# Prologue of a decoder layer: the order of its loads and masks, and the engines that prepare its input

## What was changed

`xp` is loaded behind `Tz`, and `Wf` by ScalarE's queue behind the stores of the kernel, of which ScalarE issues two of four. The shift by 32 is three VectorE copies in place of two DMAs. The sum of the weights stands ahead of the masks on VectorE, its product ahead of the convolution on TensorE. ScalarE makes the masks of chunks 2 and 3 straight from PSUM; VectorE keeps chunks 0 and 1. GpSimd clears two blocks of rows earlier and leaves `xp` alone: VectorE doubles it in the residual's addition, and a product of a row of ones with the bias goes into PSUM ahead of each `W_out` product.

```diff
...
@@ -156,6 +156,11 @@
             "sc_ready hm_ready ht_done hq_ready dn_done s3_ready")
         var3, rstd3, y_ready = sems("var3 rstd3 y_ready")
         out_dma = [sem(f"out_dma{i}") for i in range(2)]
+        def store_kernel(eng, c):
+            eng.dma_start(kpad[c:c + 1, (L - 1) * 32:].rearrange("a (q n) -> (a q) n", q=8),
+                          KS[32 * c:32 * c + 8, :, :].rearrange("q r d -> q (r d)")).then_inc(kp_dma, 16)
         block = ctx.enter_context(nc.Block())
...
@@ -176,26 +181,14 @@
                              ctxT[:, 1024 * c:1024 * c + 1024]).then_inc(ld_ctx[c], 16)
             sp.wait_ge(const_set, 1)
             sp.dma_start(kpad[:, 0:(L - 1) * 32], zrow[:, :]).then_inc(kz_dma, 16)
-            sp.dma_start(Wf[:, :, :], wfn).then_inc(ld_f, 16)
-            sp.dma_start(xp[:, :, :], xprm).then_inc(ld_xp, 16)
-            def shift(half):
-                sp.wait_ge(z_ready, 4)
-                s = slice(64 * half, 64 * half + 64)
-                sp.dma_start(U[0:T - L, 1, s, :], U[L:T, 0, s, :]).then_inc(u_dma, 16)
             sp.wait_ge(ks_ready, 1)
             sp.wait_ge(kz_dma, 16)
-            for c in range(4):
-                sp.dma_start(kpad[c:c + 1, (L - 1) * 32:].rearrange("a (q n) -> (a q) n", q=8),
-                             KS[32 * c:32 * c + 8, :, :].rearrange("q r d -> q (r d)")).then_inc(kp_dma, 16)
-            shift(0)
+            for c in range(2):
+                store_kernel(sp, c)
             sp.wait_ge(kp_dma, 16 * 4)
             sp.dma_start(Tz[:, :, :, :].rearrange("p c r d -> p c (r d)"),
                          bass.AP(kpad.tensor, 0, [[32, 128], [KROWS * 32, 4], [1, L * 32]])).then_inc(tz_dma, 16)
-            shift(1)
+            sp.dma_start(xp[:, :, :], xprm).then_inc(ld_xp, 16)
             sp.dma_start(mk8[:, :], mask).then_inc(ld_mask, 16)
             for n in range(PAIRS):
...
@@ -225,6 +218,14 @@
             signal(g.memset(ones[:, :], 1.0), const_set, 3)
+            def clear_rows(k):
+                i, a, b = ((1, 96, 128), (2, 64, 128), (3, 64, 128), (3, 32, 64))[k]
+                signal(g.memset(U[a:b, i, :, :], 0.0), u_zero, k + 1)
+            clear_rows(0)
+            clear_rows(1)
             def norm_terms(i, s, var, mv, ve, rs, ready):
                 pool.wait_ge(var, i + 1)
                 did(g.tensor_scalar(ve[:, s], mv[:, s, 1], LN_EPS, None, ALU.add))
...
@@ -233,16 +234,8 @@
             for i in range(4):
                 norm_terms(i, slice(4 * i, 4 * i + 4), var0, mv0, ve0, rs0, rstd0)
-            for k, (i, a, b) in enumerate(((1, 96, 128), (2, 64, 128), (3, 64, 128), (3, 32, 64))):
-                signal(g.memset(U[a:b, i, :, :], 0.0), u_zero, k + 1)
-            pool.wait_ge(ld_xp, 16)
-            pool.wait_ge(ld_rows, 16)
-            for i in range(4):
-                s = slice(4 * i, 4 * i + 4)
-                did(g.tensor_tensor(xp[:, s, :], xp[:, s, :], xp[:, s, :], ALU.add))
-                signal(g.tensor_tensor(xp[:, s, :], xp[:, s, :],
-                                       boutB.unsqueeze(1).to_broadcast([128, 4, D]), ALU.add), xb_ready, i + 1)
+            clear_rows(2)
+            clear_rows(3)
             for p in range(2):
                 signal(g.memset(vx[:, p, :, :], 0.0), vx_set, 2 * p + 1)
                 v32 = vx[:, p, :, 0:H * 32].rearrange("p b (h c) -> p b h c", c=32)
...
@@ -313,8 +306,13 @@
             def keys_evac(c):
                 act.wait_ge(k_proj, c + 1)
-                a.activation(KT[:, 4 * c:4 * c + 4, :], PB[c % 2][:, :].rearrange("p (b t) -> p b t", b=4),
-                             ACT.Copy).then_inc(k_ready, 1)
+                keys = PB[c % 2][:, :].rearrange("p (b t) -> p b t", b=4)
+                if c < 2:
+                    a.activation(KT[:, 4 * c:4 * c + 4, :], keys, ACT.Copy).then_inc(k_ready, 1)
+                else:
+                    for m in range(4):
+                        ins = a.activation(KM[:, m, 4 * c:4 * c + 4, :], keys, ACT.Copy, scale=rowmask[:, m:m + 1])
+                    ins.then_inc(k_ready, 1)
                 act.wait_ge(v_proj, c + 1)
                 a.activation(Vc[:, 4 * c:4 * c + 4, :], PB[3 - c % 2][:, :].rearrange("p (b d) -> p b d", b=4),
                              ACT.Copy).then_inc(vc_ready, 1)
...
@@ -329,12 +327,17 @@
             standardise(xin, 1, range(4, 8), nb0_ready, rs0, nb0, xhat_ready)
             act.wait_ge(k_done, 1)
             a.activation(KS[0:104, :, :], PB[2][0:104, :].rearrange("p (r d) -> p r d", d=32), ACT.Copy).then_inc(ks_ready, 1)
+            act.wait_ge(ks_ready, 1)
+            act.wait_ge(kz_dma, 16)
+            for c in range(2, 4):
+                store_kernel(act, c)
+            act.dma_start(Wf[:, :, :], wfn).then_inc(ld_f, 16)
             keys_evac(0)
             shift(0, 2)
             shift(0, 3)
             shift(1, 2)
             shift(1, 3)
+            act.wait_ge(ld_rmask, 16)
             for c in range(1, 4):
                 keys_evac(c)
...
@@ -539,16 +542,18 @@
                                                  in1=betaB, op0=ALU.mult, op1=ALU.add)
                 ins.then_inc(z_ready, 1)
+            dve.wait_ge(z_ready, 4)
+            for q in range(3):
+                v.tensor_copy(U[L * q:L * q + L, 1, :, :], U[L * q + L:L * q + 2 * L, 0, :, :]).then_inc(u_dve, 1)
+            dve.wait_ge(ld_f, 16)
+            v.tensor_reduce(wsum[:, :], Wf[:, :, :], AX.X, ALU.add, apply_absolute_value=True).then_inc(wsum_ready, 1)
             dve.wait_ge(ld_rmask, 16)
-            for c in range(4):
+            for c in range(2):
                 dve.wait_ge(k_ready, c + 1)
                 for m in range(4):
                     ins = v.tensor_scalar(KM[:, m, 4 * c:4 * c + 4, :], KT[:, 4 * c:4 * c + 4, :],
                                           rowmask[:, m:m + 1], None, ALU.mult)
                 ins.then_inc(km_ready, 1)
-            dve.wait_ge(ld_f, 16)
-            v.tensor_reduce(wsum[:, :], Wf[:, :, :], AX.X, ALU.add, apply_absolute_value=True).then_inc(wsum_ready, 1)
             dve.wait_ge(wsum_done, 1)
             v.tensor_scalar(mw[:, :], PB[3][:, 0:3], 1.0 / (D * INNER), QMIN, ALU.mult, ALU.max).then_inc(mw_ready, 1)
...
@@ -571,9 +576,10 @@
                 bs = GROUPS[i]
                 s = slice(bs[0], bs[-1] + 1)
                 dve.wait_ge(wout_done, i + 1)
-                dve.wait_ge(xb_ready, bs[-1] // 4 + 1)
-                v.tensor_tensor(x1[:, s, :], xp[:, s, :], PB[W_BANK[i]][:, 0:128 * len(bs)]
-                                .rearrange("p (b e) -> p b e", e=D), ALU.add).then_inc(s1_ready, 1)
+                dve.wait_ge(ld_xp, 16)
+                v.scalar_tensor_tensor(out=x1[:, s, :], in0=xp[:, s, :], scalar=2.0,
+                                       in1=PB[W_BANK[i]][:, 0:128 * len(bs)].rearrange("p (b e) -> p b e", e=D),
+                                       op0=ALU.mult, op1=ALU.add).then_inc(s1_ready, 1)
                 dve.wait_ge(s1_ready, i + 1)
                 stats(x1, st1, mv1, bs, var1)
...
@@ -762,23 +768,23 @@
                     ins = mm(PB[3 - c % 2][:, 128 * b:128 * b + 128], ctxs[:, c, 128 * b:128 * b + 128], Wv)
                 ins.then_inc(v_proj, 1)
-            pe.wait_ge(u_dma, 16 * 2)
+            pe.wait_ge(wsum_ready, 1)
+            pe.wait_ge(const_set, 3)
+            pe.wait_ge(vc_ready, 3)
+            mm(PB[3][:, 0:3], ones[:, :], wsum[:, :]).then_inc(wsum_done, 1)
+            pe.wait_ge(u_dve, 3)
             pe.wait_ge(u_act, 4)
             pe.wait_ge(u_zero, 4)
             pe.wait_ge(tz_dma, 16)
             for c in range(32):
-                if c == 16:
-                    pe.wait_ge(wsum_ready, 1)
-                    pe.wait_ge(const_set, 3)
-                    pe.wait_ge(vc_ready, 4)
-                    mm(PB[3][:, 0:3], ones[:, :], wsum[:, :]).then_inc(wsum_done, 1)
                 for j in range(4):
                     ins = mm(PA[32 * j:32 * j + 32, 64 * c:64 * c + 64].rearrange("p (b i) -> p i b", i=NL),
                              Tz[:, j, :, c], U[:, :, 32 * j + c, :])
             ins.then_inc(conv_done, 1)
             pe.wait_ge(k_ready, 4)
+            pe.wait_ge(vc_ready, 4)
             pe.wait_ge(mw_ready, 1)
+            pe.wait_ge(ld_rows, 16)
             def out_weights(i):
                 pe.wait_ge(yT_ready, GROUPS[i][-1] // 4 + 1)
...
@@ -786,7 +792,9 @@
                     pe.wait_ge(s1_ready, 4)
                 for b in GROUPS[i]:
                     o = 128 * (b - GROUPS[i][0])
-                    ins = mm(PB[W_BANK[i]][:, o:o + 128], yT[:, b, :, :].rearrange("p i r -> p (i r)"), Wout)
+                    bank = PB[W_BANK[i]][:, o:o + 128]
+                    mm(bank, ones[0:1, :], boutB[0:1, :], stop=False)
+                    ins = mm(bank, yT[:, b, :, :].rearrange("p i r -> p (i r)"), Wout, start=False)
                 ins.then_inc(wout_done, 1)
             def x1_turn(i):
...
@@ -821,7 +829,7 @@
                 if b >= 1:
```

(8 more changed lines are left out.)

## The computation

```python
def layer(x, ctx, mask, ...):                      # x, ctx: 16 x 128 x 128, f32
    # 1: diagonal state-space layer (a causal convolution over time, per channel)
    xn = (x - mu) / sqrt(var + 1e-5) * ln_gamma + ln_beta
    dA, dB = exp(-exp(log_A) * dt[:, None]), B_param * dt[:, None]     # dt = exp(log_dt), 64 states
    h = dA * h + dB * u;  y = sum_n(C_param * h) + D_param * u         # scan over 128 steps
    x = layernorm(x + (x + y @ W_out.T + b_out))
    # 2: cross attention, 16 heads of 8; q from x, k and v from ctx
    x = layernorm(x + masked_softmax(clip(q @ k.T / sqrt(8), -50, 50), mask) @ v @ W_o.T)
    # 3: ternary feed-forward, inner width 512; weights scaled by 1 / mean(|w|) and rounded to -1, 0, 1
    x = layernorm(x + bitlinear(silu(bitlinear(x, w_gate)) * bitlinear(x, w_up), w_down))
```

## Baseline

| what | value |
|---|---|
| time, median of 3 runs | 178.5 us |
| the profiled execution's own time / its span | 177.34 / 175.6 us |
| busy: TensorE, VectorE, ScalarE, GpSimd | 112.2, 133.0, 104.6, 70.6 us |
| VectorE busy in 27 to 40 us | 12.55 of 13 us |
| TensorE busy in 27 to 40 us, granted clock | 6.94 us, 0.56 |
| granted clock in 40 to 48 us | 0.50 |
| DMA busy share in 10 to 20 us | 0.71 |
| GB/s moved by DMA in 10 to 16.25 / to 17.5 / to 21.25 us | 378 to 433 / 157 / 20 to 31 |
| end of VectorE's last step of the unshifted input | 20.24 us |
| a ScalarE evacuation of keys or values, 128x512 | 0.57 to 0.60 us |

### Its profile

How to read it: one execution, slowest core, us unless ns; L and a number is a source line. 1 busy time by engine, 2 the same in 40 slices (tenths; PEclk the granted TensorE clock), 3 DMA queues, 4 the chain that set the end, 5 groups by cost and what they waited for, 6 DMA issues and landing times.

```text
span 175.6 us, 4845 instructions
## 1 busy us (share of the span) xinstructions
PE 112.2 (64%) x1895; PEld 83.4 (47%) x1898; DVE 133.0 (76%) x380; ACT 104.6 (60%) x201; POOL 70.6 (40%) x111
## 2 busy tenths in 40 slices
PE   0060976449855559799999979886634866666450
PEld 0050654438734446576767757664413433333230
DVE  6899988996795433356877778779479899999941
ACT  3890396000065555586666865765665999998540
POOL 3279999960166100204132331311220055555552
PEclk9999997555599786999999999999995899999965
DMA  3798299100000000000000000000000000000001
GB/s 86 246 401 335 51 290 287 55 0 4 0 0 2 4 0 4 0 4 0 4 4 6 0 4 0 4 4 0 2 4 0 0 32 30 30 30 27 14 23 60
DMA packets 3807, 8.97 MB, mean 51 GB/s; under 512 B 677, under 2 KB 1830, under 8 KB 3658
## 3 DMA queue, kind: packets, MB, share of 16 engines
q1 hardware_dynamic: 3786, 8.67, 14.3%
HBM read 6.75 MB, written 1.13 MB: 45 GB/s over the span
## 4 chain that ended last, share of the span: by engine, by line
PE 32%; DVE 30%; ACT 22%; issue 12%; POOL 2%; ACTq 0%; DVEq 0%; POOLq 0%
PE PA L739 15%; PE PB L739 12%; ACT Tz L359 9%; DVE KM L546 6%; DVE sm L682 5%; DVE U L674 4%; DVE st L486 3%; DVE U L695 2%; ACT U L326 2%; ACT x L311 2%; PE PB L929 2%; ACT X L306 2%; PE PB L863 1%; ACT U L366 1%; ACT P L304 1%
## 5 line engine op out<-in xcount | busy, mean ns | idle before, releaser
L359 ACT ACTIVATE Tz<-PA 128x1024 f32<-128x1024 f32 x32 | 32.7, 1028 | 18.8 <-PE PA L739 18.8
L594 DVE TENSOR_SCALAR Tz<-Tz 128x1024 f32<-128x1024 f32 x32 | 22.3, 696 | 18.5 <-ACT Tz L359 18.5
L739 PE MATMUL PA<-QT,KM 32*128 32x128 f32 x512 | 19.8, 293 | 6.4 <-ACT Tz L359 6.4
L739 PEld LDWEIGHTS PA<-QT,KM 32*128 32x128 f32 x512 | 17.0, 195 | 9.8 <-issue 9.8
L311 ACT ACTIVATE x<-x,nb,rs 128x128 f32<-128x128 f32 x20 | 8.8, 514 | 17.9 <-POOL nb L269 17.9
L929 PE MATMUL PB<-Ws,U 128*128 128x128 f32 x64 | 10.8, 304 | 13.1 <-ACT U L435 13.1
L256 POOL COPY vx<-Vc 128x128 f32<-128x128 f32 x16 | 5.9, 371 | 31.9 <-PE PB L739 31.3
L739 PE MATMUL PB<-Tz,vx 128*32 128x128 f32 x512 | 18.1, 285 | 0.0
L546 DVE TENSOR_SCALAR KM<-KT,rowmask 128x512 f32<-128x512 f32 x16 | 16.0, 1068 | 1.7 <-ACT KT L316 1.7
L739 PEld LDWEIGHTS PB<-Tz,vx 128*32 128x32 f32 x512 | 13.6, 113 | 3.7 <-issue 2.5
L929 PEld LDWEIGHTS PB<-Ws,U 128*128 128x128 f32 x64 | 7.4, 151 | 16.3 <-ACT U L435 16.3
(11 more groups left out here) (105 smaller groups left out, 272.8 us busy)
## 6 DMA issues: line engine op xcount, KB each, us to landing
Tz<-kpad SPq DMA_DIRECT2D x1, 2048.0 KB, 11.5
x<-xrev SPq DMA_DIRECT2D x4, 256.0 KB, 4.7
x1T<-ctxT SPq DMA_DIRECT2D x2, 512.0 KB, 7.8
xp<-xprm SPq DMA_DIRECT2D x1, 1024.0 KB, 11.3
out<-U SPq DMA_DIRECT2D x8, 128.0 KB, 1.9
Wf<-wfn SPq DMA_DIRECT2D x1, 768.0 KB, 9.0
U<-U SPq DMA_DIRECT2D x2, 384.0 KB, 7.6
Ws<-heads_w SPq DMA_DIRECT2D x1, 384.0 KB, 7.1
```

Of the source, the lines that this page charges most:

```text
L359: a.activation(Eb[:, u % 4, :], PA[:, 1024 * (u % 2):1024 * (u % 2) + 1024], ACT.Exp, scale=float(DH) ** -0.5).then_inc(exped, 1)
L594: v.tensor_scalar(Eb[:, u % 4, :], Eb[:, u % 4, :], E50, EM50, ALU.min, ALU.max).then_inc(clipped, 1)
L739: return t.matmul(o, l, r, start=start, stop=stop)
```

## Forecast, written ahead of the run

It took VectorE's masks, the weight sum and the convolution's second half as the bound, with transfers landing near 33 us behind. 178.5 - 7.1 (earlier convolution end) + 2.3 (bias products) = 173.7 us, range 171.0 to 176.6.

## On the chip

Change in run time: +3.5%.

The changed kernel took 184.56 us, the median of 4 runs (183.17 to 185.59), against 178.2 us before (177.68 to 179.01): a ratio of 1.0348, 95% interval 1.0266 to 1.0429. The forecast was 173.7 us, so it missed in direction.

A forecast was written before the change was run, and what follows sets the result against it.

The forecast's parts named there:

- The bias products: 16 products ahead of the output products, eight before the first transposes, four before the first query; 0.48 us each, 2.3 charged.
- The overlap: Around the output products: other work hides part of the 16 added products' time, so only 2.3 us is charged.
- The prologue: Up to the convolution's end: masks and weight sum shortened, convolution starts near 29.3 and ends at 36.7, 7.1 us gained.
- The stall in the kernel powers: TensorE's 4.48 us standstill mid kernel powers, read as instruction fetching behind data; moving 1.8 MB ends it some 4 us sooner.
- The Toeplitz load: Transfer of the convolution's matrix: starts near 17 us, takes 11.5 us or less, lands by 28.5.
- The sum: Whole kernel: 178.5 less 7.1 gained plus 2.3 given back, 173.7 us.
- strongest way to a slower kernel: Stall stays, Toeplitz matrix lands at 32.5, convolution gains 4.0, bias costs 4.3: 178.8 us; slower overall given 0.05.

## Looking back

### Why the prediction was wrong

The main cause: the 16 one-row bias products, put between the output products, cost 15.4 us (184.56 us with them, 169.17 without). It is not the extra work: the same 16 products taken from 128 rows gave 170.92 us. It is the alternation of one-row with 128-row products, and the half clock that came with it.

- **The bias products (wrong, and it turned the sign).** The prediction charged 2.3 us net for them; they cost 15.4. It priced a product at 0.48 us, from a row in which four 128-row products at half clock took 1.91 us from the first start to the last end. That row's neighbours were products of their own shape. Alternating, every product, the 16 output products too, started 0.39 to 0.42 us after the one before at full clock, against 0.22 when all have 128 rows: about 0.19 us of pause at each change, in both directions. At half clock the time from start to start was 0.72 us, about 0.3 above the 0.43 of output products that follow one another (in the kernel before they start at 45.30, 45.73, 46.16 and 46.58 us). With the same one-row columns in 5 wide products, and so a third of the changes, the loss fell to 5.5 us. Only products of 1 and of 128 rows were tried; what other numbers of rows would cost is open.
- **The clock (not foreseen).** With one-row products in the stage the granted clock went to 0.50 from 38 to 66 us, though TensorE was busy 24.83 of those 28 us; without them, or with 128 rows, it was 0.97 over the stage. An estimate from these times from start to start: 32 products x (0.41 - 0.22) = 6 us are pauses at full clock, and some 26 products x (0.72 - 0.41) = 8 us the half clock. Whether the pauses or the few rows drew the clock down is open; no run parts the two.
- **The overlap (wrong).** Of 16 x 0.48 = 7.7 us the prediction charged 2.3 and left the rest to overlap. Some room there was: without bias products TensorE did the first eight output products in 2.02 us and then stood for 2.71 us ahead of the first transposes. But the eight pairs took 9.73 us, far over it. The kernel places eight pairs ahead of the first transposes, four ahead of the first query product and four ahead of the third transposes, TensorE ran them in that order, and the chain went through all of them, in blocks of 9.73, 6.64 and 7.01 us.
- **The prologue (right in kind, too small).** Masks and weight sums off the chain were to bring 7.1 us; the convolution ended 9.3 us sooner, at 34.52 us. It started at 28.43, forecast 29.3, released by ScalarE's evacuation of chunk 2, as forecast. It then ran at full clock, 6.03 us in place of 7.3, which was not forecast and is in part luck: with the same prologue and no bias products it was at half clock until 33.4 us and ended at 35.38. About half of the gain comes with the bias taken from GpSimd: in the kernel before with that alone the convolution ended at 39.40 us, 4.5 sooner, as VectorE's last twelve masks took 6.81 us in place of 10.89. Without bias products the kernel is 9.0 us faster than before (178.14 us in the same comparison, ratio 0.9475).
- **The stall in the kernel powers (half right).** TensorE stood still in the middle of the kernel powers, read as instruction fetching behind data transfers; taking 1.8 MB of loads from that stretch was to end it 4 us sooner. It shortened from 4.48 to 2.06 us, and TensorE resumed at 14.87 in place of 17.27 us. In the kernel before the end of the stall met the end of the transfers; in the kernel after no packet of data moved from 13 us on, so full queues are not all of it. The traces list instruction packets by themselves. In both kernels one of 16 KB and then one of 8 KB came around the stall, in 14 to 15 and 16.5 to 17 us in the kernel before, in 12 to 12.5 and 13.5 to 14 us in the kernel after, and TensorE resumed 0.4 and 0.9 us after the second had landed. That supports the reading; but these packets do not name their engine, so it is not shown. The Toeplitz load was issued at 18.26 us, forecast near 17, but took 9.7 us in place of 11.5 and so landed at about 28.0, forecast by 28.5.
- **The sum.** The prediction's strongest way to a slower kernel was 0.3 us slower, with a prologue that fails. The real one had a prologue better than forecast and a stage behind it that doubled.

The Trainium skill, "TensorEngine Tiling (Array Packing)", section "Key Properties", says that a change of tiling mode drains TensorE. If a product of one row counts as another mode than one of 128, the trace agrees, with about 0.19 us of pause at each change at full clock; taking the same bias from 128 rows removed it.

### What to carry to other kernels

Price a small product by its neighbours: ahead of planning with a row of a product's duration, look whether the products around it have the same number of rows, since here every change between 1 and 128 cost a pause of about 0.19 us at full clock, and the clock fell to half behind the first of them. A bias that goes into PSUM by a product is better taken from all 128 rows (ones of 1/128 against a bias that stands on every partition): 170.92 us against 184.56, and 1.75 above leaving it out. And judge a bundle by its stages, since a prologue that gained 9 us was hidden here by one of its parts.

### What was not expected of the hardware

TensorE can look busy and be at half its clock for long: 24.83 of 28 us busy at a granted 0.50. That VectorE's masks would be faster without GpSimd beside them was forecast, but not how much: the masks, 128x512 in f32, took 1.07 us each on average in the kernel before and 0.48 us in the kernel after, with GpSimd idle between 26 and 30 us. Not all of GpSimd's work matters alike. In the kernel before, the ten masks that ran beside its additions or its long memsets took 1.18 to 2.11 us, the other six, four of them beside its copies, 0.47 to 0.51. The kernel after, groups of instructions between 20 and 66 us (busy us, mean ns):

```profile
L314 ACT ACTIVATE KM<-PB,rowmask 128x512 f32<-128x512 f32 x8 | 5.0, 726 | 0.0
L547 DVE COPY U<-U 32x2048 f32<-32x2048 f32 x3 | 4.4, 1468 | 0.1
...
L554 DVE TENSOR_SCALAR KM<-KT,rowmask 128x512 f32<-128x512 f32 x8 | 3.3, 484 | 0.0
```

VectorE kept half of the masks and needed 3.3 us for 8, against 16.0 for 16; its three copies took 4.4 us. ScalarE's masks out of PSUM took 0.73 us each, but they overlap: four took 2.42 us.
